# Experts written out, gates from the tangent, and another order at the handover to the experts

## What was changed

It does three things. On ScalarE and VectorE the six middle experts are written out instead of looped over in pairs, so that the expert's number is a constant. The gates are taken from the hyperbolic tangent of half the gap, with one addition and multiplication for each gate, where before they came from the exponential, a sum, a reciprocal and a product; the gelu's table is asked for at group 4. And at the handover to the experts, ScalarE takes the first two chunks' activations ahead of the last set's tangent, VectorE interleaves the first chunks' splits in another order, and TensorE's positions of the last set move from behind two first products to behind four; the list products of the first two blocks stand one chunk later or where they were.

```diff
--- before.py
+++ after.py
@@ -654,10 +654,12 @@
                         if subs_next == SUBS:
                             pe.wait_ge(gathered_third, longs * 16 + 16)
                         transpose_block(subs_next)
+                    if isinstance(b, int) and b == 0 and f == 3:
+                        positions(SETS - 1)
                     chunk_split(b, f - 3)
                     second_product(u, f - 3, subs)
-                    if isinstance(b, int) and b < 2 and f % 2 == 1 and f >= 5:
-                        list_slots(LAST_SET + 2 * b + (f - 5) // 2)
+                    if isinstance(b, int) and b < 2 and f >= 6:
+                        list_slots(LAST_SET + 2 * b + f - 6)
                 chunk_split(b, FC - 3)
                 second_product(u, FC - 3, subs)
                 if u_next is not None:
@@ -705,7 +707,6 @@
             pe.wait_ge(row_copied, GROUPS * TILES)
             for f in range(OPEN):
                 first_product(0, f)
-            positions(SETS - 1)
 
 
             def expert(u, e):
@@ -777,7 +778,7 @@
 
             def odds(s):
                 act.wait_ge(gap_ready, s + 1)
-                act.activation(ratio[:, :], gap[:, :], ACT.Exp).then_inc(ratio_ready, 1)
+                act.activation(ratio[:, :], gap[:, :], ACT.Tanh, scale=0.5).then_inc(ratio_ready, 1)
 
             def scale_hidden(g):
 
@@ -807,14 +808,14 @@
                 if g == GROUPS - 1:
                     split_rows(0)
                 copy_back(g)
+                if g == JOINED:
+                    act.activation(warm_sb[:, :], empty_sb[:, 0:1], ACT.Gelu_apprx_tanh)
                 if g % JOINED == 0 and g > 0:
                     odds(g // JOINED - 1)
                 if 2 <= g < 2 + PIECES:
                     split_piece(0, g - 2, 32)
 
-            odds(SETS - 1)
             act.wait_ge(late_in, 16 * LATE)
-            act.activation(warm_sb[:, :], empty_sb[:, 0:1], ACT.Gelu_apprx_tanh)
 
             def gelu(u, b, f, subs=SUBS):
 
@@ -827,6 +828,8 @@
             def one_block(u, e, b, piece0, last=False, subs=SUBS):
                 for f in range(FC):
                     gelu(u, b, f, subs)
+                    if isinstance(b, int) and b == 0 and f == 1:
+                        odds(SETS - 1)
                     if f == 6 and not last:
                         act.wait_ge(h_open, b * FC + FC)
                         split_rows(b + 1)
@@ -852,12 +855,10 @@
             act.wait_ge(plan_ready, 1)
             _, _, end = plan_of(act, 0)
             expert(0, 0, EARLY - 1, end, end)
-            with act.Fori(0, E // 2 - 1) as pair:
-                for u in (1, 0):
-                    e = pair * 2 + (2 - u)
-                    bias(u, e)
-                    start, short_at, end = plan_of(act, e)
-                    expert(u, e, start, short_at, end)
+            for e in range(1, E - 1):
+                bias(e % 2, e)
+                start, short_at, end = plan_of(act, e)
+                expert(e % 2, e, start, short_at, end)
             bias(1, E - 1)
             start, short_at, end = plan_of(act, E - 1)
             with act.Fori(start, short_at) as b:
@@ -996,9 +997,8 @@
             def set_gates(s):
 
                 dve.wait_ge(ratio_ready, s + 1)
-                after(mark(dve.tensor_scalar(gate[:, 1, :], ratio[:, :], 1.0, None, ALU.add)))
-                after(mark(dve.reciprocal(gate[:, 0, :], gate[:, 1, :])))
-                after(mark(dve.tensor_tensor(gate[:, 1, :], gate[:, 0, :], ratio[:, :], ALU.mult)))
+                dve.tensor_scalar(gate[:, 0, :], ratio[:, :], -0.5, 0.5, ALU.mult, ALU.add)
+                after(mark(dve.tensor_scalar(gate[:, 1, :], ratio[:, :], 0.5, 0.5, ALU.mult, ALU.add)))
                 after(mark(dve.tensor_tensor(picked[:, :, :, :], chosen[:, :, :, :],
                                              gate[:, :, :].unsqueeze(3).to_broadcast([P, 2, TS, E]), ALU.mult)))
                 after(mark(dve.tensor_tensor(rows[s % ROW_RING][:, :, GATE_AT:GATE_AT + E], picked[:, 0, :, :],
@@ -1236,10 +1236,10 @@
             split_rows(0)
             take_gates(0, first=True)
             choose(SETS - 1)
+            split_chunk(0, 0)
             set_gates(SETS - 1)
-            split_chunk(0, 0)
+            split_chunk(0, 1)
             find_slots(SETS - 1)
-            split_chunk(0, 1)
             list_third_block()
 
 
@@ -1302,11 +1302,9 @@
                 one_block(0, 0, b, None)
             _, _, end = plan_of(dve, 0)
             expert(0, 0, EARLY - 1, end, end)
-            with dve.Fori(0, E // 2 - 1) as pair:
-                for u in (1, 0):
-                    e = pair * 2 + (2 - u)
-                    start, short_at, end = plan_of(dve, e)
-                    expert(u, e, start, short_at, end)
+            for e in range(1, E - 1):
+                start, short_at, end = plan_of(dve, e)
+                expert(e % 2, e, start, short_at, end)
             start, short_at, end = plan_of(dve, E - 1)
             with dve.Fori(start, short_at) as b:
                 one_block(1, E - 1, b, None)
```

## The computation

```python
# B, S, D = 128, 64, 256 ; E, F, TOP_K = 8, 1024, 2 ; T = 8192 rows
ys = y / sqrt(256)
d = rsqrt(einsum('bi,io->bo', ys * ys, weight * weight) + 1e-8)
hidden = einsum('bsi,io->bso', x * ys[:, None, :], weight) * d[:, None, :]

logits = hidden.reshape(T, D) @ wr.T
vals, idx = top_k(logits, 2)
gating = softmax(logits where chosen, -inf elsewhere)      # two gates per row
pos = cumsum(mask, axis=0) - 1                             # position of a row in its expert
keep = mask & (pos < cap)                                  # cap = 2560 rows for each expert
dispatch[e, pos] = row                                     # kept rows of each expert, in order
h = gelu_tanh(einsum('ecd,edf->ecf', rows[dispatch], w1) + b1)
wy = (einsum('ecf,efd->ecd', h, w2) + b2) * gate
out = x + segment_sum(wy, dispatch)
```

## The kernel as it stood

| | |
|---|---|
| time, median of 3 runs | 928.7 us (927.84 to 929.36) |
| the profiled execution: own time | 929.16 us |
| the profiled execution: span | 927.0 us |
| mean granted clock of TensorE in it | 0.992 |
| TensorE busy (matmul) | 903.6 us, 97% of the span |
| ScalarE busy | 543.0 us, 59% |
| VectorE busy | 486.7 us, 52% |
| GpSimd busy | 436.4 us, 47% |
| chain that ended last | PE 92%, issue 3%, ACT 2%, DVE 2% |

### Profiler output for the unedited kernel

One profiled execution on the slowest core, in us unless ns is written; L12 is line 12 of the kernel. 1 busy time (PEld: TensorE's weight loads), 2 busy tenths in 40 slices (PEclk: granted clock), 3 DMA queues, 4 the chain that ended last, 5 costly groups with the idle time before them and its releaser, 6 DMA issues.

```text
span 927.0 us, 20314 instructions
## 1 busy us (share of the span) xinstructions
PE 903.6 (97%) x6627; PEld 866.5 (93%) x6627; DVE 486.7 (52%) x1166; ACT 543.0 (59%) x1292; POOL 436.4 (47%) x472
## 2 busy tenths in 40 slices
PE   9999999999999999989999999989999999999995
PEld 6666799999999999989999999989999999999995
DVE  6589867546455554435444554435444644544442
ACT  4888655646566665656556665655566655664552
POOL 0000324555466555654446645654466544674453
PEclk9999999999999999999999999999999999999998
DMA  9675492543523353333523442333334231342232
GB/s 344 230 251 185 154 314 36 95 95 48 130 46 59 53 138 46 52 60 45 132 39 50 69 125 46 61 55 94 73 52 60 52 51 29 57 66 40 47 46 25
DMA packets 56119, 84.53 MB, mean 91 GB/s; under 512 B 6848, under 2 KB 45264, under 8 KB 55664
## 3 DMA queue, kind: packets, MB, share of 16 engines
q0 software_dynamic: 28592, 38.20, 26.9%
q1 hardware_dynamic: 25760, 44.87, 14.2%
q10 hardware_dynamic: 1696, 0.58, 0.2%
HBM read 53.71 MB, written 38.31 MB: 99 GB/s over the span
## 4 chain that ended last, share of the span: by engine, by line
PE 92%; issue 3%; ACT 2%; DVE 2%; DVEq 0%; ACTq 0%; POOLq 0%; POOL 0%
PE bank L609 13%; PE bank L623 13%; PE bank L625 13%; PE bank L626 13%; PE bank L610 13%; PE bank L611 13%; PE bank L512 5%; PE bank L597 3%; PE bank L525 2%; PE bank L527 1%; PE bank L560 1%; PE bank L492 1%; ACT sb_x L755 0%; ACT sb_h_hi L823 0%; ACT sb_hid_t L791 0%
## 5 line engine op out<-in xcount | busy, mean ns | idle before, releaser
L823 ACT ACTIVATE sb_h_raw<-bank,sb_b_now 128x384 f32<-128x384 f32 (+1 forms) x416 | 223.4, 537 | 257.6 <-PE bank L611 240.1
L1232 DVE TENSOR_TENSOR sb_h_lo<-sb_h_raw,sb_h_hi 128x384 fp32r<-128x384 f32 (+1 forms) x416 | 213.3, 513 | 280.5 <-ACT sb_h_hi L823 264.6
L623 PE MATMUL bank<-sb_w_hi,sb_h_hi 128*128 128x256 f32 x1064 | 305.2, 287 | 1.2 <-DVE sb_h_lo L1232 1.2
L436 POOL DMA_INDIRECT out_rows<-sb_y,sb_add_ids x154 | 254.2, 1650 | 102.0 <-issue 51.8
L625 PE MATMUL bank<-sb_w_lo,sb_h_hi 128*128 128x256 f32 x1064 | 300.2, 282 | 0.0
L626 PE MATMUL bank<-sb_w_hi,sb_h_lo 128*128 128x256 f32 x1064 | 298.9, 281 | 0.0
L609 PE MATMUL bank<-sb_xt_hi,sb_w_hi 128*128 128x384 f32 (+1 forms) x832 | 265.9, 320 | 7.7 <-ACT sb_h_hi L823 7.7
L611 PE MATMUL bank<-sb_xt_hi,sb_w_lo 128*128 128x384 f32 (+1 forms) x832 | 261.8, 315 | 0.0
L610 PE MATMUL bank<-sb_xt_lo,sb_w_hi 128*128 128x384 f32 (+1 forms) x832 | 261.7, 315 | 0.0
L823 ACT ACTIVATE sb_h_hi<-bank,sb_b_now 128x384 fp32r<-128x384 f32 (+1 forms) x416 | 220.9, 531 | 0.0
L623 PEld LDWEIGHTS bank<-sb_w_hi,sb_h_hi 128*128 128x128 f32 x1064 | 200.8, 189 | 2.1 <-DVE sb_h_lo L1232 2.1
(11 more groups left out here) (144 smaller groups left out, 582.5 us busy)
## 6 DMA issues: line engine op xcount, KB each, us to landing
sb_w_raw<-in_w SPq DMA_DIRECT2D x16, 1024.0 KB
hidden<-sb_rows SPq DMA_DIRECT2D x4, 2112.0 KB, 9.5
sb_x<-in_x_t SPq DMA_DIRECT2D x16, 512.0 KB, 5.8
out_rows<-in_x SPq DMA_DIRECT2D x16, 512.0 KB, 7.0
out_rows<-sb_y,sb_add_ids POOLq DMA_INDIRECT x155, 3.7
sb_xg<-hidden,sb_gather_ids POOLq DMA_INDIRECT x133
sb_b<-in_b SPq DMA_DIRECT2D x1, 1024.0 KB, 9.9
hidden<-sb_empty SPq DMA_DIRECT2D x4, 132.0 KB, 7.8
```

Of the source, the lines that this page charges most:

```text
L436: pool.indirect_dma_start(out, bass.IndirectOffsetOnAxis(add_ids[:, s:s + 1], axis=0), y[s][:, :], None, compute_op=ALU.add,).then_inc(add ...
L623: pe.matmul(y, hi, w_hi[u][:, cols], start=(f == 0 and (s != 1 or only is not None)), stop=False, skip_group_check=True)
L823: ins = act.activation(h[:, 0:subs * P], h_bank[f % H_BANKS][:, 0:subs * P], ACT.Gelu_apprx_tanh, bias=b1_now[u][:, f:f + 1])
L1232: dve.tensor_tensor(h_lo[f % RING][:, cols], h_raw[f % RING][:, cols], h_hi[f % RING][:, cols].bitcast(F32), ALU.subtract).then_inc(h_read ...
```

## Measured

Run time went down by 1.6%.

The kernel after takes 913.64 us (median of 5 runs, 913.23 to 913.82), where 928.7 us were measured before (927.84 to 929.9) in the same runs: a ratio of 0.9838, with a 95% interval of 0.9824 to 0.9851. That is 15.1 us less. Its profiled execution has a span of 911.4 us at a mean granted clock of 0.996.

What follows compares the result with a forecast made beforehand. TensorE, busy 97% of the span, was taken to bound the kernel. The jumps back (10.5 us) and the handover (2.5 us) sum to 13.0 us, and 928.7 less that is 915.7 us, range 912.0 to 920.5.

Steps and rivals of the forecast that it cites:

- The two jumps back: Starts of the third and fifth expert: written out, TensorE's idle time and low clock go, 10.8 us, counted as 10.5.
- The clock's share: TensorE's mean granted clock of 0.91 behind each jump back: 0.09 of 20 us, or 1.8 us each time.
- That the jump as such costs the stall: Pair loop: written out, all six experts are reached by running on, like the second, with TensorE busy at full clock.
- The handover: Handover to the experts: third product about 2.7 us earlier, idle and most low clock gone, about 3 us, counted as 2.5.
- The rival: Written-out experts: first-run code stalls like the jump, six starts pay 5.4 us, about 947.8 us; chance of slower 0.03.

## Looking back

### Why the prediction was right, and what it had not seen

The prediction was 915.7 us, 13.0 us less than before; measured were 913.64 us, 15.1 us less. The main cause of the outcome is the stall with which ScalarE, and less so VectorE, fetched their instructions anew at each of the two jumps back in the pair loop: without it, by the experts written out alone, the kernel took 917.3 us, 11.0 us less than the kernel before beside it. The rest, some 4 us, is the shorter gates and the handover. Below, the lead is the time by which the same transposes of a block start earlier on TensorE in the trace after.

- *The two jumps back, counted at 10.5 us of 10.8.* Right in the place, the wait and the size. The prediction took TensorE's idle time (3.4 and 3.8 us) and the time at the lower clock (0.91 as the mean of 20 us, at each) from the windows behind the two jumps, and the start of the second expert, reached without a jump, as what would be left. The windows after are all busy at full clock, the lead grows by 5.4 and 5.9 us there, and written out alone the experts gained 11.0 us. The clock's share of it, 1.8 us at each jump, doesn't come in every execution: with VectorE's experts alone written out, TensorE stood idle for 3.20 us at the second jump and the granted clock stayed at 1.00.
- *That the jump as such costs the stall.* Here the prediction was incomplete. With the loops kept, and only the gates and the handover changed, the kernel took 913.55 us, the same as with the experts written out: ScalarE jumped back and fetched nothing. With one instruction less ahead of the loop (a 0.20 us activation that nothing needs) the kernel before took 919.05 instead of 927.62 us; with one instruction more the kernel after with its loops kept took 923.15 instead of 913.55 us, and ScalarE stood still for 3.07 and 2.71 us again. So ScalarE's jump back costs according to where the loop stands in the instruction stream. The prediction read "written out" as the only way out of the stall; the change had a second one in it by accident, the table load that the tangent saves. Their gains are not to be added: either removes ScalarE's stall, and the other then finds nothing left of it. Writing out was enough by itself, as predicted; beside the other two parts of the change it was not needed.
- *The handover, counted at 2.5 us after something is given back.* Nearly right: the lead grows by 2.7 us between the first block's transposes, ahead of the handover, and those of a block of the first expert behind it. The third product no longer waits for the last set's gap, exponential and table load, the positions don't wait for their mask, and TensorE's clock stays at its upper level (1.00, where the mean had been 0.57 for 4 us). Part of the 2.7 us is the clock, which doesn't fall every time: with the handover as before it fell in four traced kernels of five; in the fifth, with VectorE's experts alone written out, it stayed at 1.00 and this stretch took 1.5 us less. The prediction held back half a microsecond of about 3 for the third block's gather, which is paced by transfers that don't move. Nothing was given back there: TensorE waits once behind the handover in the first expert, for 0.9 us, before and after alike, and the lead is 3.9 us there and 4.0 us ahead of the first jump.
- *The term that was missing.* The gates of the three sets ahead of the handover, 0.42 us shorter each on VectorE, for which the prediction put nothing. They stand ahead of the lists that TensorE's list products wait for, and brought 1.1 us before the handover began (87.5 us from the first transposes back to the first block's, where it had been 88.6). With them the sum would have been 14.1 us.
- *The rival: code run for the first time stalls as well.* It would have made 947.8 us. All six middle experts now run through code that ScalarE and VectorE see once, and TensorE waits for neither at any of them: in the whole trace after, it waits 1.1 us for ScalarE's chunks, at the handover and in the first expert, and 0.3 us for VectorE's, in the last. Fetching ahead in a straight line is hidden here.

The Trainium skill, "Runtime: NRT & Kernel Launch", in "Instruction fetch mechanics", says that the sequencer fetches the next block while it runs the current one, and that a taken branch whose target isn't in the two blocks held must fetch it before it goes on. The traces agree: TensorE waits for no straight code of the middle experts, and ScalarE stands still for about 5 us at its jump with the fetches, and not without them. The page gives fetch blocks of 16 KiB; the packets that ScalarE's and VectorE's jumps called for had 8 KB here.

What stays open: which instruction of the loop falls on which block was not measured, only that one instruction decides. For VectorE the place of the loop was not tried alone: its stall is 4.5 us and harmless in the kernel with both loops kept, where its loop stands four instructions earlier than before, and 5.1 to 5.7 us and felt by TensorE where it stands as before and ScalarE doesn't stall.

### What to carry to other kernels

An "issue" wait at the head of a loop whose code is long can be the price of fetching that code again; look for it where a loop of several hundred instructions jumps back, compare it with the packets of the instruction queue, and price it by the engine that waits behind, its clock included. Before taking credit for an unrolling, or blame for a small edit elsewhere, count the instructions ahead of such a loop: a neighbour edit that adds or removes one instruction can switch the stall on or off, and two kernels that differ by it are not a fair comparison of anything else. Written-out code stalled TensorE in none of these runs, at either of two places in the stream.

### What the runs showed of the hardware that was not expected

One instruction of ScalarE that took 0.20 us and stood some 300 us or more ahead of the loop's first jump was worth 8.6 us in one kernel and 9.6 us, the other way, in another. Around the first jump back the instruction queue moved 7 packets of 8 KB with the stall and 3 without. The same idle time did not always bring the clock down: behind 1.01 and 0.50 us at the handover its mean was 0.65 from 112 to 116 us in the kernel before, and 1.00 with VectorE's experts alone written out. The tangent ran from the table that the gelu uses: the kernel after loads two tables in all, at 1.28 us each, where the kernel before loaded three.
